# Attention block on eight cores: transposes for a selecting matmul, and another order of products, copies and gates

### Which function is being tuned?

```python
mod = (silu(c) @ wmod).reshape(B, 6, 1, D)
sa, ca, ga, sb, cb, gb = mod[:, 0], ..., mod[:, 5]
ga = (2 * (ga >= 0) - 1) * maximum(abs(ga), 0.25)     # gb the same
h = layernorm(x) * (1 + ca) + sa
k, v, q = heads(h @ w_in.T)
logits = q @ k.T / sqrt(16) + bias[head, i - j]       # bias: a sum of 16 bumps for each offset
x = x + ga * (softmax(logits) @ v)
h = layernorm(x) * (1 + cb) + sb
x = x + gb * fp4_linear(silu(fp4_linear(h, w_gate)) * fp4_linear(h, w_up), w_down)
```

### What was edited?

In the first block the rows of the third chunk are normalised ahead of the loop over chunks; ScalarE modulates a chunk before it takes the unit's result; the table's sum is spread over seven units instead of four; the values of the third chunk are formed behind the last unit, together with those of the fourth; the stacks of head 0 are loaded when their own two parts are stored. The modulation rows are formed among the first maxima of the second block, copied out by ScalarE, and the gates are computed on GpSimd, as are the small constants. The first shift is turned after six items of the second pass of maxima. In the loop the accumulator is turned by four transposes, ScalarE copies out all four groups, and GpSimd adds them in two operations; the accumulator is copied one tile earlier.

```diff
@@ -110,6 +110,8 @@
         wdg = keep("wdg", [P, FT, D], fp32)
         f_raw = keep("f_raw", [P, FR], fp32)
         f_q = keep("f_q", [P, FR], fp32)
+        wmod_sb = f_q[:, 0:FC * 6 * D].rearrange("p (f n) -> p f n", n=6 * D)
+        c_rep = keep("c_rep", [P, FC, P], fp32)
         f_max = keep("f_max", [P, FB], fp32)
         f_inv = keep("f_inv", [P, FB], fp32)
 
...
+            table_units, weight_units = range(first_unit[2] - 1), range(first_unit[2], first_unit[NCK])
             table_part = lambda n: [(n + k) * KG // len(table_units) for k in range(2)]
             WP = FR // len(weight_units)
             WB = WP // BLOCK
             assert FR % len(weight_units) == 0 and WP % BLOCK == 0
-            rows_unit = first_unit[NC]
+            values_of = [[g] if g < NCK - 2 else [] for g in range(NCK - 1)] + [[NCK - 2, NCK - 1]]
             is_q = lambda m: m < FC
             LOW = lambda m: 1 if is_q(m) else 2
...
@@ -238,10 +237,16 @@
                             sp.wait_ge(s_gst, 32)
                             load_max_table(sp, 0)
 
-                    for m in range(2 * FC):
+                    def stored(m):
                         sp.wait_ge(s_part[m], 16 * (NC if is_q(m) else NCK))
+
+                    stored(0)
+                    stored(FC)
                     sp.wait_ge(s_scale, 1)
                     load_stacks(sp, 0)
+                    for f in range(1, FC):
+                        stored(f)
+                        stored(FC + f)
 
                 @block.gpsimd
                 def _(pool):
...
@@ -293,14 +298,22 @@
                                                         bias=mod_col[:, 0, f:f + 1], scale=mod_col[:, 1, f:f + 1])
                         last.then_inc(s_hT, 1)
 
+                    def keep_values(g):
+                        act.wait_ge(s_v, g + 1)
+                        t0 = (NCK - 1 - g) * TPC
+                        nc.scalar.copy(v_st[:, :, t0:t0 + TPC, 0:HD].rearrange("p h t d -> p t h d"),
+                                       pv.rearrange("p t (h d) -> p t h d", d=HD)).then_inc(s_vst, 1)
+
                     root(0)
+                    root(1)
                     modulate(0)
-                    root(1)
                     root(2)
                     for g in range(NCK):
                         units = chunk_units[g]
                         for j in range(len(units) + 1):
                             n = first_unit[g] + j
+                            if j == len(units) // 2 and g + 1 < NCK:
+                                modulate(g + 1)
                             if j < len(units):
                                 m = units[j]
 
@@ -313,12 +326,8 @@
                                 nc.scalar.mul(part[:, m, LOW(m), :], rest[:, m, :], QK_SCALE).then_inc(s_mid, 1)
                                 if n - 1 in table_units:
                                     bumps(*table_part(n - 1))
-                            if j == len(units) // 2 and g + 1 < NCK:
-                                modulate(g + 1)
-                        act.wait_ge(s_v, g + 1)
-                        t0 = (NCK - 1 - g) * TPC
-                        nc.scalar.copy(v_st[:, :, t0:t0 + TPC, 0:HD].rearrange("p h t d -> p t h d"),
-                                       pv.rearrange("p t (h d) -> p t h d", d=HD)).then_inc(s_vst, 1)
+                        for v in values_of[g]:
+                            keep_values(v)
 
                 @block.vector
                 def _(dve):
...
@@ -378,20 +387,6 @@
                                                            ALU.mult, ALU.add)
                         last.then_inc(s_hn, 1)
 
-                    def gates():
-
-                        dve.wait_ge(s_rowp, 1)
-                        src = pT[0][:, 0, 0:2 * D].rearrange("p (r d) -> p r d", d=D)
-                        dst = mod_row[:, GA:GB + 1, :]
-                        link(nc.vector.tensor_scalar(sgn[:], src, 0.0, 2.0, ALU.is_ge, ALU.mult))
-                        link(nc.vector.tensor_single_scalar(dst, src, -1.0, ALU.mult))
-                        link(nc.vector.tensor_tensor(dst, src, dst, ALU.max))
-                        link(nc.vector.tensor_single_scalar(dst, dst, 0.25, ALU.max))
-                        link(nc.vector.tensor_scalar_add(sgn[:], sgn[:], -1.0))
-                        link(nc.vector.tensor_tensor(dst, sgn[:], dst, ALU.mult))
-                        nc.vector.tensor_copy(mod_row[:, SB, :], p_rows[SB])
-                        nc.vector.tensor_scalar_add(mod_row[:, CB, :], p_rows[CB], 1.0)
-
                     statistics(0)
                     normalise_rows(0)
 
...
@@ -401,10 +396,11 @@
                     statistics(1)
                     normalise_rows(1)
                     statistics(2)
+                    normalise_rows(2)
 
                     for g in range(NCK):
-                        if 0 < g < NCK - 1:
-                            normalise_rows(g + 1)
+                        if 0 < g and g + 2 < NCK:
+                            normalise_rows(g + 2)
                         units = chunk_units[g]
                         for j in range(len(units) + 1):
                             n = first_unit[g] + j
@@ -416,8 +412,6 @@
                                                                in1=part[:, m, 0, :], op0=ALU.mult,
                                                                op1=ALU.subtract).then_inc(s_rest, 1)
                             if j > 0:
-                                if n == rows_unit + 2:
-                                    gates()
                                 if n - 1 in table_units:
                                     table_sum(*table_part(n - 1))
                                 if n - 1 in weight_units:
...
@@ -465,24 +459,13 @@
                                                         hT[:, u, f, 0 if is_q(m) else 1, :],
                                                         start=(f == 0), stop=(f == FC - 1))
                             last.then_inc(s_qk, 1)
-                            if n == rows_unit:
-
-
-                                pe.wait_ge(s_hT, NC)
-                                pe.wait_ge(s_rep, 1)
-                                pe.wait_ge(s_wmod25, 16)
-                                for row, piece in ((GA, 2), (GB, 5), (SB, 3), (CB, 4)):
-                                    for f in range(FC):
-                                        last = nc.tensor.matmul(p_rows[row], c_rep[:, f, :],
-                                                                wmod_sb[:, f, piece * D:(piece + 1) * D],
-                                                                start=(f == 0), stop=(f == FC - 1))
-                                last.then_inc(s_rowp, 1)
-                        after(pe, s_vst, g)
-                        for k in range(TPC):
-                            for f in range(FC):
-                                last = nc.tensor.matmul(pv[:, k, :], hT[:, u, f, 1, k * P:(k + 1) * P],
-                                                        winT[:, f, D:2 * D], start=(f == 0), stop=(f == FC - 1))
-                        last.then_inc(s_v, 1)
+                        for v in values_of[g]:
+                            after(pe, s_vst, v)
+                            for k in range(TPC):
+                                for f in range(FC):
+                                    last = nc.tensor.matmul(pv[:, k, :], hT[:, v % 2, f, 1, k * P:(k + 1) * P],
+                                                            winT[:, f, D:2 * D], start=(f == 0), stop=(f == FC - 1))
+                            last.then_inc(s_v, 1)
 
 
 
...
@@ -663,9 +653,20 @@
 
                         pe.wait_ge(s_acc, i + 1)
                         for t in range(TPC):
-                            last = nc.tensor.matmul(p_log[:, bank, t * (HD + 1):(t + 1) * (HD + 1)],
-                                                    accT[:, i % 2, t * P:(t + 1) * P], sel[:, :], start=True, stop=True)
+                            last = nc.tensor.transpose(p_log[:, bank, t * P:(t + 1) * P], accT[:, i % 2, t * P:(t + 1) * P],
+                                                       ident)
                         last.then_inc(s_turn, 1)
+
+                    def mod_rows(row):
+                        if row == GA:
+                            pe.wait_ge(s_rep, 1)
+                            pe.wait_ge(s_wmod25, 16)
+                        for f in range(FC):
+                            last = nc.tensor.matmul(p_log[:, row // 2, row % 2 * D:(row % 2 + 1) * D], c_rep[:, f, :],
+                                                    wmod_sb[:, f, PIECE_OF[row] * D:(PIECE_OF[row] + 1) * D],
+                                                    start=(f == 0), stop=(f == FC - 1))
+                        if row == CB:
+                            last.then_inc(s_rowp, 1)
 
                     def turn_weights(k):
                         which, f, t0, t1 = f_jobs[k]
@@ -692,12 +693,15 @@
 
```

(102 more changed lines are left out.)

### What did one profiled run look like?

The page is one execution under the profiler, slowest core; times in us unless marked ns, Lnnn a source line. Parts: engine busy times, 40 slices in busy tenths (PEclk is TensorE's granted clock), DMA queues, the critical chain, the costliest instruction groups (busy, mean ns, idle before and its releaser), DMA issues. The chain is left out here.

```text
span 616.7 us, 19161 instructions; the slowest of 8 cores (596.7 to 616.7 us)
## 1 busy us (share of the span) xinstructions
PE 537.7 (87%) x7970; PEld 238.3 (39%) x7970; DVE 480.8 (78%) x1377; ACT 355.5 (58%) x718; POOL 186.8 (30%) x365
## 2 busy tenths in 40 slices
PE   2867958699999989999999999999999970879996
PEld 2635731223333333334334334334333420345554
DVE  7574288687788869998999988998998325789983
ACT  5393320177677757787787877887887661212220
POOL 3133110112244536556567431231231112021100
PEclk9896875578888979999999999999999995879996
DMA  8621339200533606416425325415511000000000
GB/s 250 203 103 67 124 104 225 62 3 10 135 77 67 138 4 142 103 42 141 102 43 141 90 55 141 109 36 140 127 24 48 2 2 1 0 0 19 18 16 19
DMA packets 22615, 48.27 MB, mean 78 GB/s; under 512 B 4736, under 2 KB 14208, under 8 KB 22528
## 3 DMA queue, kind: packets, MB, share of 16 engines
q1 hardware_dynamic: 20480, 46.90, 30.3%
q0 software_dynamic: 2048, 0.15, 0.3%
HBM read 40.92 MB, written 5.96 MB: 76 GB/s over the span
## 5 line engine op out<-in xcount | busy, mean ns | idle before, releaser
L785 DVE CUSTOM_DVE_ANT_0 part_out<-p_max,sum_tab 128x512 bf16<-128x512 f32 x512 | 325.0, 687 | 51.0 <-PE p_max L622 50.7
L761 ACT ACTIVATE probs<-p_log 128x512 f32<-128x512 f32 x512 | 269.9, 607 | 97.4 <-PE p_log L640 97.1
L622 PE MATMUL p_max<-k_st,q_st 48*32 48x512 f16 x2048 | 196.6, 411 | 9.8 <-DMA q_st<-q_scr 9.2
L631 PE MATMUL p_log<-q_st,k_st 50*32 50x512 f16 x2048 | 165.4, 396 | 8.0 <-DMA q_st<-shiftT 6.1
L640 PE MATMUL p_log<-bias_win,pick 64*32 64x512 f16 x2048 | 164.3, 394 | 0.1
L652 PE MATMUL p_acc<-probs,v_st 128*17 128x512 f32 x1024 | 140.7, 620 | 5.0 <-ACT accT L743 4.2
L631 PEld LDWEIGHTS p_log<-q_st,k_st 50*32 50x32 f16 x2048 | 45.0, 93 | 132.7 <-ACT probs L761 101.8
L622 PEld LDWEIGHTS p_max<-k_st,q_st 48*32 48x32 f16 x2048 | 52.9, 93 | 63.1 <-DVE part_max L785 37.3
L876 POOL DMA_DIRECT2D q_st<-shiftT x64 | 37.1, 580 | 89.1 <-ACT shiftT L754 89.0
L640 PEld LDWEIGHTS p_log<-bias_win,pick 64*32 64x32 f16 x2048 | 53.0, 95 | 24.8 <-issue 2.2
L883 POOL TENSOR_SCALAR neg_max<-row_max 128x4 f32<-128x4 f32 x32 | 7.1, 223 | 151.0 <-DVE row_max L793 151.0
(11 more groups left out here) (116 smaller groups left out, 524.4 us busy)
## 6 DMA issues: line engine op xcount, KB each, us to landing
bias_win<-g_scr SPq DMA_DIRECT2D x64, 190.0 KB, 7.1
sum_tab<-g_scr SPq DMA_DIRECT2D x16, 736.0 KB, 5.8
k_st<-k_scr SPq DMA_DIRECT2D x32, 192.0 KB, 6.2
k_scr<-part SPq DMA_DIRECT2D x8, 384.0 KB, 3.2
q_st<-q_scr SPq DMA_DIRECT2D x32, 96.0 KB, 6.2
X<-in_x SPq DMA_DIRECT2D x4, 512.0 KB, 11.4
q_scr<-part SPq DMA_DIRECT2D x4, 384.0 KB, 2.9
f_raw<-in_w_gu SPq DMA_DIRECT2D x1, 1408.0 KB, 14.6
```

The source lines that it names most:

```text
L622: last = nc.tensor.matmul(p_max[lo:lo + COLS, max_slot(s, x), :], q_st[side:side + STACK, b, at + lo:at + lo + COLS], k_st[side:side + STA ...
L631: nc.tensor.matmul(p_log[lo:lo + COLS, bank_of(i, POS_LOG[kt]), :], k_st[side:side + rows, stack(i), kt * P + lo:kt * P + lo + COLS], q_st ...
L761: nc.scalar.activation(probs[:, kt, :], p_log[:, bank_of(i, POS_LOG[kt]), :], ACT.Exp).then_inc(s_prob, 1)
L785: nc.vector.tensor_tensor_reduce(out=part_out[:, max_slot(s, x), :], in0=p_max[:, max_slot(s, x), :], in1=sum_tab[:, buf(s), at:at + CH], ...
```

### What were the times without the change?

| | us |
|---|---|
| median of 3 runs (617.85 to 636.2) | 620.37 |
| the profiled execution | 618.46 |
| its span, slowest core (core 3) | 616.7 |
| spans of cores 0 to 7 | 604.5, 596.7, 608.5, 616.7, 603.0, 597.3, 614.0, 607.8 |

### What happened to the run time?

Change in run time: -7.3%.

| | before, us | changed, us |
|---|---|---|
| median | 619.11 | 572.78 |
| all runs | 617.61 to 636.2 | 570.48 to 576.68 |
| the profiled execution, its span | 618.46, 616.7 | 576.68, 574.9 |

The ratio of the comparison is 0.9266, 95% interval 0.9187 to 0.9344: faster, by 46 us. The medians of this table leave out nothing; this ratio, and the times and ratios of the experiments, leave out disturbed runs like that of 636.2 us, which took some per cent longer than the others of their kernel.

A forecast was written before the change was run, and what follows sets the result against it. Projections, first row maxima and the loop, with TensorE busy 177.50 of 180.00 us, were taken to bound the slowest core. Terms 18 - 1 + 6 - 2 + 18 - 1 = 38 us, from about 619 to 581 us, range 567 to 601.

The forecast's parts named there:

- forecast gain of 38 us: Whole kernel: 18 - 1 + 6 - 2 + 18 - 1 us, taken from about 619 us.
- The loop, 18 us forecast: Loop of 32 steps: cheaper turning of the accumulator, 19 us, and its earlier copy, 5 us, less VectorE's part; 18 us counted.
- four transposes hold TensorE 0.44 us: Loop: one transpose starts 0.11 us before its successor, against 1.06 us for selection by matmul; 0.6 us a step saved.
- The earlier accumulator copy: Loop: copying the accumulator earlier gives up to 0.2 us a step, counted as 5 us.
- VectorE would take back part: Loop: VectorE, busy 161.67 of 180 us, takes back part of the gain, so 18 us is counted.
- The projections, 18 us forecast: Projections: 6.95 us wait, 4.37 us modulation rows, 4.38 us values and about 2 us more go; some 18 us saved.
- each of the two moved products counts whole: Projections: modulation rows (4.37 us) and third chunk's values (4.38 us), moved behind the last key products, save their full times.
- The first maxima, 1 us forecast: Row maxima before the loop: VectorE paces them, so the moved rows mostly fit TensorE's pauses and cost 1 us.
- The first shift, 6 us forecast: Before the loop: the first shift is turned in the second pass of maxima, so its 6.12 us transfer wait goes.
- The gates in GpSimd's queue, 2 us forecast: Before the second shift: six gate operations take GpSimd some 9 us; 2 us charged as cost.
- The last sum on GpSimd, 1 us forecast: End of the kernel: the last of the group sums moved to GpSimd costs 1 us.
- The slower end: Loop: late GpSimd sums delay each next shift, TensorE stands about 1.5 us a step, 629 us; slower by over 2%: 0.02.

### Why was the prediction right, and where its sum was off?

The main cause of the measured outcome is the one forecast: TensorE bounds the projections up to the last key product and every step of the loop (it is busy 10.80 of the 10.80 us of a steady step), and the change takes work and waits off it in both. That is 34 of the 46 us measured: on a second chip the changed kernel took 572.8 us against 607.0, and no core of either kernel showed a granted clock under 0.92 in the runs compared. The other 12 us are a lower clock of four cores of the kernel before on the first chip: in one execution they span 607.8 to 616.7 us at a mean of 0.891 to 0.897, the other four 596.7 to 604.5 us at 0.925 to 0.930. So the forecast gain of 38 us was 4 us too high for the work; that the measured gain came out above it and not below is the clock's doing, which the forecast did not foresee.

- The loop, 18 us forecast: the mechanism is right, the size was 12 us on cores of like clock (medians of 373.7 us before and 361.8 us after, from the first logits to the last copy of a turned accumulator). The 19.9 us by which the slowest cores of the two kernels differ there is more by chance: the one of before had five steps of 12.89 us at a clock of 0.81. The steady step did fall, from 11.43 to 10.80 us. It was said that four transposes hold TensorE 0.44 us, since one started 0.11 us before its successor in the projections, so that 0.6 us would be won on the selecting matmul. In the loop they hold it 0.58 us and the matmul held it 1.00, and with the matmul put back alone the step was 11.20 us: 0.40 us won. The earlier accumulator copy, forecast at up to 0.2 us (6.4 us in 32 steps, where the sum has 5), gave 0.23 us (11.03 us with the copy put back alone, which took some 5 us more in all). It was also said that VectorE would take back part; in the steady step it took nothing, as TensorE has no wait there. What took back part, and stood in no term, is that the first two steps got about 3 us longer (below) and that single steps that run long add up to 8 us in place of 3, for no cause that the profile shows.
- The projections, 18 us forecast: 17 us on cores of like clock (the row maxima start at 90.0 us before and 73.0 us after), 20.8 us on the slowest cores. The wait for the third chunk's rows was 6.95 us and was worth that: with the table's sum and those rows put back alone, the maxima started 7.6 us later and the kernel took 581.8 us. The step that failed is that each of the two moved products counts whole: with the values of the third chunk put back alone the maxima started no later and the kernel took 574.24 us, within the noise of the changed kernel's 572.8. A wait of 5.4 us for the store of the chunk before, which the faster order had brought, had taken over there. The modulation rows counted more than their 4.4 us: put back with their gates, they moved the start by 8 us, as VectorE's chain of gates also held the last parts.
- The first maxima, 1 us forecast for the moved rows: this step failed. The two passes took 4.6 us more with the rows among them (23.5 us in the median core, against 18.9 us with rows and gates put back). The estimate took VectorE as the pace and the pauses of TensorE as room; but TensorE's clock there was 0.50, one row took it 2 us in one piece, and VectorE, with three buffers of 0.61 us ahead of it, ran dry for 0.94 to 1.44 us each time. On a core whose clock stood at 0.84 the passes took 19.9 us with the rows among them.
- The first shift, 6 us forecast: right. The wait for its transfer (6.12 us) is gone.
- The gates in GpSimd's queue, 2 us forecast: the wait they cause was well sized, 1.61 us for the second shift, but not what follows from it. With rows and gates put back the first two steps of the loop took 20.9 us and not 24.4: TensorE did not stop there, and its granted clock went from 0.50 to 1.00 some 6 us behind the first logits instead of 12. Moving the rows and gates, which the sum counts as a gain of 1.4 us (4.4 - 1 - 2), came out even: put back together they gave 573.8 us against 572.8, no difference that can be told.
- The last sum on GpSimd, 1 us forecast: not seen; the time behind the last copy is 110.9 us before and 110.7 after. The slower end, GpSimd's sums pushing each shift past its place, did not come: steady steps have no such wait.
- Missing from the sum: the granted clock of the kernel before. On cores 2, 3, 6 and 7 it averaged 0.891 to 0.897, and at 0.81 a step took 12.89 us. The page of before shows it on core 3; the sum was made as if a step saved were all that could change.

The Trainium skill, TensorE: Matmul & The Clock Gate, Part 4, gives about 275 ns for a transpose within a kernel, for bf16. The 270 ns that the trace gives a single 128x128 fp32 transpose in the projections agree in size; the cost in a queue, 0.58 us for four, is half of what four such durations add up to.

Left open: some 2 us of the projections' gain (the earlier modulation, the loading of head 0 as soon as its own parts are stored) and the earlier first shift were not run by themselves; what the steps put back add to the time is 3 to 5 us less than they add to 32 steady steps; and why four cores had a lower clock on one chip is not known.

### What carries over to other kernels?

Price a short instruction by how long after it the next one of its engine starts, in the place where it will run: four transposes cost 0.58 us in the loop, where their spacing elsewhere promised 0.44 and their durations 1.1. When several things are moved off a chain, only as many count as the next wait allows, so look for the store or the load that will end last once they are gone. Idle pauses of an engine are room only for pieces shorter than the buffers behind it can bridge, at the clock that the stretch really has. And a short wait just where TensorE starts its long run can cost more than itself: 1.6 us stood for about 3 us here.

### What was not expected of the hardware?

The kernel before had a lower granted clock on four of eight cores on one chip (0.891 to 0.897 over the span, 607.8 to 616.7 us) and on none in the runs compared on another (no core under 0.92, 607.0 us in the median); the changed kernel took 572.8 us on both. Gains measured against such a kernel differ: 46 and 34 us. It is not a trait of the kernel before: with the rows and gates put back, cores 4 and 5 of the execution of 584.52 us show 0.81 from 130 to 170 us and steps of 12.2 us instead of 10.8, and one execution of the changed kernel on the second chip took 620.26 us with four cores at 0.803 to 0.856. So look at the clock of every core on both sides before a gain is put down to a change.

Both kernels have single steps that are much longer than the rest, with TensorE stopped inside a run of products for no cause that the profile shows, as here at 162 us in the changed kernel, core 1:

```profile
164.96 0.39 PE L630 MATMUL p_log<-bias_win,pick 64*32 64x512 f16 x1 [2.72 <-issue]
...
166.72 0.61 PE L621 MATMUL p_log<-q_st,k_st 50*32 50x512 f16 x4
```

The products behind it take 0.61 us instead of 0.40, and this step took 15.27 us instead of 10.80. The granted clock is 1.00 up to 164 us, 0.50 from 166 to 168 us and 1.00 again from 170 us, so the stop costs twice. The DMA engines' share is 0.98 to 1.13 from 156 to 164 us, but other such bursts pass without a stop (1.02 to 1.08 from 314 to 320 us on the same core); whether transfers bear on it no run tests.
